# Cross-attention on one Trainium2 core: the 64 tail keys of two heads transposed together, the last key's term added by GpSimd

## The diff under test

The 1601 keys are taken as twelve chunks of 128, a tail of 64 and the last key. In the device arrays of keys and mask the tail and the rest (last key and padding) are put ahead of the chunks, and the tail once more behind them. Odd heads take their scores from column 0 on (tail, rest, chunks), even heads from column 64 on (rest, chunks, tail). So the tail of an even head and that of the odd head behind it lie side by side in the ring of probabilities, and one transpose of 128 columns turns both: two transposes per tile of queries in place of four. ScalarE's copy of them has 256 columns in place of 512. The values of the tail are given twice, once with zeros below and once with zeros above, and the four products with the tail contract over 128 rows in place of 72. The last key is left out of the products: VectorE copies its four probabilities per query aside, and GpSimd multiplies them by the reciprocal row sums and by the last value row, adds VectorE's part, and then adds the residual, four operations in place of one. An iteration's load has two more transfers; the split of the keys has a further copy of 64 columns. VectorE's wait for GpSimd's sums stands ahead of the reciprocal, and two initial loads share one semaphore.

```diff
-KLAST = KP - (KC - 1) * P
+FULLS = KEYS // P
+TAIL = (KEYS - FULLS * P) // 2 * 2
+REST = KP - FULLS * P - TAIL
+KTWICE = KP + TAIL
...
-        self.mask = k.sb("mask", [P, QT, KP])
+        self.mask = k.sb("mask", [P, QT, KTWICE])
         self.raw = k.sb("kraw", [P, KP])
-        self.K = k.sb("K", [P, 2, KP], F32R)
+        self.K = k.sb("K", [P, 2, KTWICE], F32R)
+        self.Vlast = k.sb("Vlast", [P, 2, D])
...
-                nc.vector.scalar_tensor_tensor(out=keys.K[:, 0, :], in0=keys.K[:, 0, :].bitcast(F32),
+                nc.vector.scalar_tensor_tensor(out=keys.K[:, 0, TAIL:], in0=keys.K[:, 0, TAIL:].bitcast(F32),
                                                scalar=keys.lows[:, :], in1=keys.raw[:, :], op0=ALU.mult,
-                                               op1=ALU.add).then_inc(keys.ready, 1)
+                                               op1=ALU.add).then_inc(keys.raw_hi, 1)
+                dve.wait_ge(keys.raw_hi, 2)
+                nc.vector.tensor_copy(keys.K[:, 0, 0:TAIL], keys.K[:, 0, KP:].bitcast(F32)).then_inc(keys.ready, 1)
...
-        sp.dma_start(self.V[:, s, :, :], self.ctxV[it * P:(it + 1) * P, :, :]).then_inc(self.in_q[s], 16)
+        for dst, src in ((self.V, self.ctxV), (self.Vtail, self.tails), (self.Vlast, self.last)):
+            sp.dma_start(dst[:, s], src[it * P:(it + 1) * P]).then_inc(self.in_q[s], 16)
...
+    BEGIN = (REST, TAIL + REST)
...
+                sp.wait_ge(part_ready, last_it * QT + QT - 2)
...
-            nc.gpsimd.tensor_tensor(out=res[:, s, qt, :], in0=part[:, qt % 2, :, :].rearrange("p j d -> p (j d)"),
-                                    in1=x1b[:, s, qt, :], op=ALU.add).then_inc(sum_ready, 1)
+            n = it * QT + qt
+            heads = res[:, s, qt, :].rearrange("p (j d) -> p j d", j=R)
+            nc.gpsimd.tensor_tensor(out=share[:, :], in0=final[:, qt % 4, :], in1=rinv[:, qt % 2, :],
+                                    op=ALU.mult).then_inc(add_chain, 1)
+            pool.wait_ge(add_chain, 3 * n + 1)
+            nc.gpsimd.tensor_tensor(out=heads, in0=share[:, :].unsqueeze(2).broadcast_to([P, R, D]),
+                                    in1=Vlast[:, s, :].unsqueeze(1).broadcast_to([P, R, D]),
+                                    op=ALU.mult).then_inc(add_chain, 1)
+            pool.wait_ge(add_chain, 3 * n + 2)
+            nc.gpsimd.tensor_tensor(out=heads, in0=heads, in1=part[:, qt % 2, :, :], op=ALU.add).then_inc(add_chain, 1)
+            pool.wait_ge(add_chain, 3 * n + 3)
+            nc.gpsimd.tensor_tensor(out=res[:, s, qt, :], in0=res[:, s, qt, :], in1=x1b[:, s, qt, :],
+                                    op=ALU.add).then_inc(sum_ready, 1)
...
-            nc.gpsimd.tensor_copy(K[:, s, :], kraw[:, :]).then_inc(kraw_hi, 1)
-            pool.wait_ge(kraw_hi, 2 * it)
-            nc.gpsimd.tensor_tensor(out=K[:, s, :], in0=K[:, s, :].bitcast(F32),
+            nc.gpsimd.tensor_copy(K[:, s, TAIL:], kraw[:, :]).then_inc(kraw_hi, 1)
+            pool.wait_ge(kraw_hi, 3 * it)
+            nc.gpsimd.tensor_tensor(out=K[:, s, TAIL:], in0=K[:, s, TAIL:].bitcast(F32),
                                     in1=lows[:, :].broadcast_to([P, KP]), op=ALU.mult).then_inc(kraw_hi, 1)
-            pool.wait_ge(kraw_hi, 2 * it + 1)
-            nc.gpsimd.tensor_tensor(out=K[:, s, :], in0=kraw[:, :], in1=K[:, s, :].bitcast(F32),
-                                    op=ALU.add).then_inc(k_ready, 1)
+            pool.wait_ge(kraw_hi, 3 * it + 1)
+            nc.gpsimd.tensor_tensor(out=K[:, s, TAIL:], in0=kraw[:, :], in1=K[:, s, TAIL:].bitcast(F32),
+                                    op=ALU.add).then_inc(kraw_hi, 1)
+            pool.wait_ge(kraw_hi, 3 * it + 2)
+            nc.gpsimd.tensor_copy(K[:, s, 0:TAIL], K[:, s, KP:].bitcast(F32)).then_inc(k_ready, 1)
...
+            begin = 0 if j % 2 else TAIL
             for c in range(2):
                 part_ = half * 2 + c
                 last = nc.tensor.matmul(SC[:, half, c, 0:KQ], Q[s][:, j, qt * P:(qt + 1) * P],
-                                        K[:, s, part_ * KQ:(part_ + 1) * KQ], start=True, stop=True)
+                                        K[:, s, begin + part_ * KQ:begin + (part_ + 1) * KQ], start=True, stop=True)
...
-            b = bank(("full", qt, j, g), it)
+            b, at = bank(("full", qt, j, g), it), BEGIN[j % 2]
             for c in range(4):
                 last = nc.tensor.transpose(T[:, b, c * P:(c + 1) * P],
-                                           prob[:, n % RING, (4 * g + c) * P:(4 * g + c + 1) * P], ident[:, :])
+                                           prob[:, n % RING, at + (4 * g + c) * P:at + (4 * g + c + 1) * P], ident[:, :])
...
         def last_chunk(it, qt):
             b = bank(("last", qt), it)
-            for j in range(R):
-                last = nc.tensor.transpose(T[0:KLAST, b, j * P:(j + 1) * P],
-                                           prob[:, (qt * R + j) % RING, (KC - 1) * P:KP], ident[:, :])
+            for m in range(2):
+                at = ((qt * R + 2 * m) % RING + 1) * KP - TAIL
+                last = nc.tensor.transpose(T[:, b, m * P:(m + 1) * P], row[:, at:at + 2 * TAIL], ident[:, :])
             last.then_inc(tr_done, 1)
...
-                    last = nc.tensor.matmul(O[tile, cols], V[0:KLAST, s, KC - 1, :],
-                                            PT[0:KLAST, qt % 2, KC - 1, cols], start=False, stop=True)
+                    last = nc.tensor.matmul(O[tile, cols], Vtail[:, s, c % 2, :], PTtail[:, qt % 2, c // 2, :],
+                                            start=False, stop=True)
...
-            nc.scalar.activation(PT[0:KLAST, qt % 2, KC - 1, :], T[0:KLAST, slot_of(("last", qt)), :],
-                                 ACT.Copy).then_inc(ev_act, 1)
+            nc.scalar.activation(PTtail[:, qt % 2, :, :].rearrange("p m t -> p (m t)"),
+                                 T[:, slot_of(("last", qt)), 0:2 * P], ACT.Copy).then_inc(ev_act, 1)
...
+            begin = cols.start + (0 if n % 2 else TAIL)
             nc.vector.tensor_tensor_reduce(
                 out=prob[:, n % RING, cols].rearrange("p (c k) -> p c k", k=KQ), in0=SC[:, half, :, 0:KQ],
-                in1=mask[:, qt, cols].rearrange("p (c k) -> p c k", k=KQ), scale=1.0, scalar=start,
+                in1=mask[:, qt, begin:begin + 2 * KQ].rearrange("p (c k) -> p c k", k=KQ), scale=1.0, scalar=start,
...
+        def keep_final(qt):
+
+            at = qt * R % RING * KP
+            nc.vector.tensor_copy(final[:, qt % 4, :].rearrange("p (a b) -> p a b", b=2),
+                                  row[:, at:at + R * KP].rearrange("p (a b) -> p a b", a=2)[:, :, 0:KP + TAIL + 1:KP + TAIL])
...
+            wait(dve, sum_ready, n - 1)
             nc.vector.reciprocal(rinv[:, qt % 2, :], rsum[:, s, qt * R:(qt + 1) * R]).then_inc(rinv_ready, 1)
             dve.wait_ge(ev_dve, count(use, at_it)[1])
             dve.wait_ge(rinv_ready, n + 1)
-
-            wait(dve, sum_ready, n - 1)
...
+                    keep_final(qt)
...
+    values = np.ascontiguousarray(keys.reshape(B, KC, P, G, D).transpose(0, 3, 2, 1, 4)).reshape(ITS, P, KC, D)
+    halves = np.zeros((ITS, P, 2, D), ctx.dtype)
+    halves[:, :TAIL, 0] = halves[:, TAIL:, 1] = values[:, :TAIL, FULLS]
+    tail, rest = np.arange(FULLS * P, FULLS * P + TAIL), np.arange(FULLS * P + TAIL, KP)
+    turn = np.concatenate([tail, rest, np.arange(FULLS * P), tail])
```

More of the change, by code:

```diff
@@ L47 @@
 NS, BOT, RD, HU = 256, 64, 48, 256
-LOW_AT, WEIGHTS_AT, CROSS_AT, OWN_AT, CD_AT, D_AT = 20992, 134144, 20992, 66080, 8704, 99872
+LOW_AT, WEIGHTS_AT, CROSS_AT, OWN_AT, CD_AT, D_AT = 20992, 134144, 20992, 67840, 8704, 101632
 BANKS = 8
@@ L112, in __init__ @@
         self.expo = Kit(nc, "feed", EXPO_AT).sb("expo", [P, 1])
-        (self.causal_in, self.b_in0, self.b_in1, self.bv_in0, self.bv_in1, self.piece_in0,
+        (self.tables_in, self.b_in0, self.b_in1, self.bv_in0, self.bv_in1, self.piece_in0,
          self.piece_in1, self.out_hi, self.out_lo, self.c_in0, self.c_in1, self.bq_in0, self.bq_in1, self.twice,
          self.a_in0, self.a_in1, self.a_hi, self.a_lo, self.expo_ready) = semaphores(
-            nc, keep, "feed", "causal_in b_in0 b_in1 bv_in0 bv_in1 piece_in0 piece_in1 out_hi out_lo c_in0 c_in1 "
+            nc, keep, "feed", "tables_in b_in0 b_in1 bv_in0 bv_in1 piece_in0 piece_in1 out_hi out_lo c_in0 c_in1 "
             "bq_in0 bq_in1 twice a_in0 a_in1 a_hi a_lo expo_ready")
@@ L151, in stage_a @@
     ident = feed.ident
-    (x_in0, x_in1, var_ready, rstd_ready, xn_ready, xt_ready, xhi_ready, xlo_ready, chain_s, const_in, rope_in,
+    (x_in0, x_in1, var_ready, rstd_ready, xn_ready, xt_ready, xhi_ready, xlo_ready, chain_s, const_in,
      w_in0, w_in1, w_in2, w_in3, whi_ready, wlo_ready, mm_done, ab_ready, roped, shi_ready, slo_ready,
      st_out0, st_out1, v_ready, v_out0, v_out1) = semaphores(
-        nc, keep, "a", "x_in0 x_in1 var_ready rstd_ready xn_ready xt_ready xhi_ready xlo_ready chain const_in rope_in "
```

(48 more changed lines are left out.)

## The program it belongs to

```python
b, s, _ = q.shape                       # 4, 512
t = k.shape[1]                          # 1601
xq = q.reshape(b, s, 8, 4, 32)
xk = k.reshape(b, t, 8, 32)
xv = v.reshape(b, t, 8, 32)             # k and v are the same context
scores = jnp.einsum('bsgrd,btgd->bgrst', xq, xk) / math.sqrt(32)
scores = scores + mask
probs = jax.nn.softmax(scores, axis=-1)
out = jnp.einsum('bgrst,btgd->bsgrd', probs, xv)
```

## Where the time went without the edit

| what | before |
|---|---|
| median time | 2990.29 us (2989.74 to 2994.59, 3 runs) |
| the profiled execution's own time | 2992.28 us |
| its span | 2990.5 us |
| busy: TensorE matmul / weight load | 2907.4 us (97%) / 2191.3 us (73%) |
| busy: VectorE / ScalarE / GpSimd | 2295.0 us (77%) / 2125.7 us (71%) / 566.9 us (19%) |

### Profiler output for the unedited kernel

How to read it: one execution, slowest core, us unless ns; L and a number is a source line. 1 busy time by engine, 2 the same in 40 slices (tenths; PEclk the granted TensorE clock), 3 DMA queues, 4 the chain that set the end, 5 groups by cost and what they waited for, 6 DMA issues and landing times. The chain is left out here.

```text
span 2990.5 us, 56003 instructions
## 1 busy us (share of the span) xinstructions
PE 2907.4 (97%) x20218; PEld 2191.3 (73%) x20218; DVE 2295.0 (77%) x5227; ACT 2125.7 (71%) x4002; POOL 566.9 (19%) x575
## 2 busy tenths in 40 slices
PE   7999999999989999999999999999999999999998
PEld 6888788766666887777777777777777777777765
DVE  5355644399989456888889888889888888888756
ACT  2122221299999124999999999999999999999865
POOL 0022221133221001112121212112121212112022
PEclk9999999999999999999999999999999999999999
DMA  5335343477776796113121213212131212212141
GB/s 173 112 121 183 127 151 120 113 188 194 185 179 150 214 287 173 36 36 71 36 71 36 71 37 86 53 36 71 36 71 36 71 36 52 55 36 60 39 135 78
DMA packets 255600, 300.42 MB, mean 100 GB/s; under 512 B 16160, under 2 KB 167904, under 8 KB 255072
## 3 DMA queue, kind: packets, MB, share of 16 engines
q1 hardware_dynamic: 255328, 296.85, 36.4%
HBM read 204.52 MB, written 92.27 MB: 99 GB/s over the span
## 5 line engine op out<-in xcount | busy, mean ns | idle before, releaser
L1292 PE MATMUL d_T<-feed_ident,d_prob 128*128 128x128 f32 x6144 | 838.3, 273 | 1.4 <-ACT d_PT L1396 0.8
L1385 ACT ACTIVATE d_prob<-d_prob,dsmall_nmax 128x1608 f32<-128x1608 f32 x512 | 836.3, 1633 | 0.7 <-DVE dsmall_nmax L1452 0.7
L1292 PEld LDWEIGHTS d_T<-feed_ident,d_prob 128*128 128x128 f32 x6144 | 732.8, 141 | 57.2 <-issue 11.9
L1396 ACT ACTIVATE d_PT<-d_T 128x512 f32<-128x512 f32 x1024 | 596.6, 595 | 148.8 <-PE d_T L1292 147.9
L1452 DVE CUSTOM_DVE_ANT_0 d_prob<-d_SC,cross_mask 128x804 f32<-128x804 f32 x512 | 508.6, 993 | 173.4 <-PE d_SC L1275 173.4
L1452 DVE CUSTOM_DVE_ANT_0 d_prob<-d_SC,cross_mask,dsmall_nmax 128x804 f32<-128x804 f32 x512 | 535.7, 1046 | 0.1
L1314 PE MATMUL ffn_O<-d_PT,near_V 128*32 128x512 f32 x3072 | 408.7, 604 | 0.0
L765 ACT ACTIVATE b_prob<-b_prob,b_nmax 128x128 f32<-128x128 f32 (+3 forms) x512 | 284.2, 562 | 101.5 <-DVE b_nmax L810 98.9
L1463 DVE COPY d_PT<-d_T 128x512 f32<-128x512 f32 x512 | 351.2, 686 | 4.7 <-PE d_T L1292 4.7
L1275 PE MATMUL d_SC<-cross_K,feed_Q 128*128 128x402 f32 x1024 | 320.4, 394 | 4.2 <-DVE dsmall_nmax L1452 3.8
L1275 PE MATMUL d_SC<-cross_K,qs_Q 128*128 128x402 f32 x1024 | 319.5, 393 | 0.0
(11 more groups left out here) (204 smaller groups left out, 4411.6 us busy)
## 6 DMA issues: line engine op xcount, KB each, us to landing
cross_kraw<-in_ctxT SPq DMA_DIRECT2D x128, 201.0 KB, 3.7
a_wraw<-in_wqkvT SPq DMA_DIRECT2D x48, 512.0 KB, 6.9
qk_hi<-a_st_hi SPq DMA_DIRECT2D x64, 256.0 KB, 2.4
qk_lo<-a_st_lo SPq DMA_DIRECT2D x64, 256.0 KB, 2.6
a_x<-in_x SPq DMA_DIRECT2D x16, 512.0 KB, 4.4
v_dram<-a_vst SPq DMA_DIRECT2D x32, 256.0 KB, 2.3
feed_K<-qk_hi SPq DMA_DIRECT2D x32, 256.0 KB, 6.9
feed_K<-qk_lo SPq DMA_DIRECT2D x32, 256.0 KB, 7.2
```

The lines of the kernel that those rows point to most:

```text
L1292: last = nc.tensor.transpose(T[:, b, c * P:(c + 1) * P], prob[:, n % RING, (4 * g + c) * P:(4 * g + c + 1) * P], ident[:, :])
L1385: nc.scalar.activation(prob[:, n % RING, :], prob[:, n % RING, :], ACT.Exp, bias=nmax[:, s, 1, n:n + 1], scale=-1.0, accum_out=rsum[:, s, ...
L1396: nc.scalar.activation(PT[:, qt % 2, 4 * g:4 * g + 4, j * P:(j + 1) * P], T[:, slot_of(use), :].rearrange("p (c t) -> p c t", t=P), ACT.Co ...
```

## Expected

TensorE was taken to set the pace in cross-attention, with about 10% slack on VectorE and ScalarE. Terms: -25 + 2 = -23 us, less 1 or 2 us for late banks, giving 2968 us, between 2952 and 2983.

## Measured

The edit hardly moved the run time (-0.37%).

The changed kernel takes 2977.58 us (median of 5 runs, 2973.83 to 2981.86) against 2990.29 us before (median of 5). The ratio is 0.9963 with a 95% interval of 0.995 to 0.9976, so between 7 and 15 us are gained, 12.7 us by the medians. The profiled execution took 2973.83 us, with a span of 2972.0 us.

What follows compares the result with a forecast made beforehand.

Steps and rivals of the forecast that it cites:

- the forecast 22 us: Whole kernel: predicted 2968 us; faster by over 0.2% with chance 0.86, within 0.2% 0.09.
- The price of a transpose: Cross-attention tail, TensorE: four weight loads at 0.111 us become two at about 0.124, saving 0.195 us per query tile.
- the matmul spans: TensorE's tail transposes: matmul busy time, 0.15 us each, would give 38 us; set aside for the smaller figure, as spans overlap.
- The count of tiles: Cross-attention stage: the 0.195 us saving was taken for all 128 query tiles, 25 us on TensorE.
- 1 or 2 us for banks that come free late: End of a query tile: late-freed banks were to take 1 or 2 us off the gain.
- Added work lies off that path: VectorE's copy, about 0.17 us against 1.4 us slack per tile; GpSimd's four operations, estimated 2 us in 12.9 us.
- The 2 us for GpSimd's chain behind the last tile: Before the routed stage: GpSimd's chain is exposed only after the last tile, costing about 2 us.
- The slower end (about 3005 us): Tile's end: copy and reduction delay VectorE, TensorE waits 0.3 us per tile, +38 - 23; chance of slower 0.05.

## Review

### Why the forecast had the right sign and about twice the size

The main cause of the measured gain is two transposes fewer per tile of queries on the engine that sets the pace: a tile inside an iteration fell from about 12.89 to 12.69 us. The main reason why the gain is 12.7 us and not the forecast 22 us is that one tile in four gains nothing. There the weight loads of the transposes wait for ScalarE's copy of the tail and then for VectorE's reduction to free PSUM banks, 0.54 us at a turn in place of 0.32, because the rotation of three banks starts anew with each iteration of 56 uses. Below, a mark is the start of VectorE's last operation of a tile, and the turn is the interval between two marks that holds the first tile of the next iteration; there are 31 turns.

- **The price of a transpose was right.** The forecast took 0.195 us per tile for two transposes, from the spacing of the weight loads, and not the 0.30 us that the matmul spans suggest. The marks showed 0.20 us, in the changed kernel and also where two of the four 128x72 transposes were left out of the kernel before (2972.2 us). For these two alone the spacing would give 2 x 0.111 = 0.22 us, so the difference fits better than its parts.
- **The count of tiles was wrong; this is the step that failed.** The forecast multiplied by all 128 tiles and allowed 1 or 2 us for banks that come free late. The interval across the turn stayed at 13.07 us against 13.09 before (13.06 to 13.10 us in 30 of the 31 turns), where 0.2 us less was forecast: about 31 x 0.2 = 6 us. With the banks rotating on across the turn the changed kernel took 2966.74 us, with the interval at 12.69 us; the kernel before with that rotation took 2984.58 us. Between the first and last mark of the stage the change is then worth 22.5 us instead of 16.3 us.
- **"Added work lies off that path" held inside the tiles, not at single places.** Without the last key's term the kernel took 2971.35 us, 6.2 us less, while the tiles inside kept their 12.69 us. The trace places the following: three intervals of 13.63 us, where a `tensor_scalar` of VectorE waits for GpSimd's key split (0.93 us above their neighbours, where before the same three stood 0.16 us above theirs: 3 x 0.77 = 2.3 us); 0.05 us at each turn for the copy ahead of the reduction, 1.6 us, which is a part of the 6 us above; and about 0.8 us ahead of the first mark, where the copy took 2.68 us in the first tile. The last reads:

```profile
1186.51 2.68 DVE L1500 COPY dsmall_final<-d_prob 128x4 f32<-128x4 f32 x1
```

```profile
1185.53 3.62 POOL L1276 TENSOR_TENSOR cross_K<-cross_kraw,cross_K 128x1608 fp32r<-128x1608 f32 x1
```

  The copy ends at 1189.19, GpSimd's addition at 1189.15: the same wait for GpSimd.
- **The 2 us for GpSimd's chain behind the last tile show in VectorE's wait, not in the end.** VectorE's layer norm behind the last tile waits for the chain, first before, then after:

```profile
2835.26 0.29 DVE L1630 BATCH_NORM_STATS2 ffn_stats<-ffn_res 128x6 f32<-128x128 f32 x1 [0.43 <-POOL ffn_res L1236]
```

```profile
2820.48 0.29 DVE L1668 BATCH_NORM_STATS2 ffn_stats<-ffn_res 128x6 f32<-128x128 f32 x1 [1.71 <-POOL ffn_res L1263]
```

  It starts 2.15 us behind the last mark in place of 0.87 us, so the chain costs 1.3 us at this place. From the last mark to the end of the span it is 2972.0 - 2818.3 = 153.7 us, against 2990.5 - 2834.4 = 156.1 us before. In the traces of the four variants this stretch is 153.1 to 155.0 us, the shortest in a kernel with the chain, so a loss at the end is not shown.
- **The slower end (about 3005 us) did not come.** It named the right place, VectorE's reduction at a tile's end, but with 0.3 us lost in every tile. The loss is the forgone 0.2 us, once in four tiles; inside an iteration a tile takes 12.69 us with the copy and without it.
- **The sum by the traces:** 6.4 + 5.4 + 0.7 + 3.8 = 16.3 us between the marks, in the order of the intervals (the last with the three stalls in it), less 1.6 us ahead of them (half of them the copy's), 14.7 us in the stage. The interval of the ratio, 7 to 15 us, holds this. The two profiled executions differ by 18.5 us of span; the other 3.8 us lie in stages that do nearly the same work in both kernels and scatter by as much among the six traces (1317.9 to 1321.7 us), so they cannot be put down to the change.

What should have been read in the trace before: the weight load of the chunk transposes waits 0.3 us eleven times in 600 us, once in an iteration, though the matmul side counts as busy for 199.92 of 200 us. A pipelined matmul's span stretches over such a gap (in the changed kernel the eight matmuls behind the turn span 1.26 us, elsewhere 1.03). This line of the waits of the kernel before says it:

```profile
PEld d_T L1292 <- issue: 3.6, 11, 0.3
```

The Trainium skill warns of this in "Perfetto Trace Analysis", section "Identifying the Most-Contended Engine": the matmul's busy share is a poor measure of headroom, the weight load's a better one. Here the trace agrees, as the gap shows only on the weight-load side. What stays open is how the 6.2 us of the last key's term divide exactly: the listed parts, 2.3 + 1.6 + 0.8 us, add up to 4.7 us, and the medians scatter by some microseconds.

### What to carry to other kernels

Before a saving is multiplied by the number of tiles, look at each kind of tile, the one behind a loop's turn above all. Here a wait that came once per iteration on the weight-load side said that another engine sets the pace there, and time taken off TensorE was not gained in that tile. Buffers that rotate should rotate on across the loop's turn: where the uses per iteration are not a multiple of the buffers, starting anew at buffer 0 shortens the distance to the last user, here from three uses to two. When GpSimd is given more work, look at which small `copy` and `tensor_scalar` operations of VectorE its long operations will now overlap.

### What the runs showed of the hardware

A 128x4 copy or `tensor_scalar` of VectorE, 0.17 us alone, took 0.92 and 2.68 us while a 128x1608 addition of GpSimd was under way, and ended within 0.04 us of it. Operations of VectorE that read PSUM did not lengthen beside GpSimd's split. The 512 copies of transposes out of PSUM all took 0.68 to 0.69 us, and the score operation, which has one operand in PSUM, took its usual 1.04 us at 1605.52 us, within GpSimd's addition from 1604.83 to 1608.47 us:

```profile
1605.52 1.04 DVE L1483 CUSTOM_DVE_ANT_0 d_prob<-d_SC,cross_mask,dsmall_nmax 128x804 f32<-128x804 f32 x1
```

Leaving out two of four transposes of 128x72 weights and putting two of 128x128 in the place of the four saved the same, 0.20 us per tile inside an iteration, although their loads have means of 115 and 140 ns.
